# Audio tower: the causal mask of the experts' scores written by 32x32 tile matmuls instead of 32x128 ones

### Which function is being tuned?

```python
q = jnp.einsum('bnsd,neod->bneso', sx, wq)        # d = 16
k = jnp.einsum('bnsd,nod->bnso', sx, wk)
causal = jnp.where(jnp.tril(jnp.ones((s, s), bool)), 0.0, -jnp.inf).astype(x.dtype)
scores = jnp.einsum('bnesd,bntd->bnest', q, k) * d ** 0.5 + causal
att = jax.nn.softmax(scores, axis=-1)
```

### Which lines change?

In `score3` the one matmul of a head that gave the mask for all four batch rows (32 rows by 128 columns of the array) becomes four, one for each batch row, each on a tile of 32x32. The operands, the streamed columns (4 experts x 32 keys = 128) and the PSUM locations written are the same together. A step has 16 mask matmuls instead of 4.

```diff
                 for n in range(NH):
                     rows = slice(32 * n, 32 * n + 32)
-                    pe.matmul(S3(j, bank)[:, n, :, QB * j:w], causA[rows, :, :].rearrange("p b t -> p (b t)"), causB[rows, :, :],
-                              start=True, stop=False, skip_group_check=True)
+                    for b in range(4):
+                        pe.matmul(S3(j, bank)[QB * b:QB * b + QB, n, :, QB * j:w], causA[rows, b, :], causB[rows, :, :],
+                                  start=True, stop=False, skip_group_check=True)
                 for n in range(NH):
                     rows = slice(32 * n, 32 * n + 32)
                     for b in range(4):
```

### What does the profiler show before the change?

The page is one execution under the profiler, slowest core; times in us unless marked ns, Lnnn a source line. Parts: engine busy times, 40 slices in busy tenths (PEclk is TensorE's granted clock), DMA queues, the critical chain, the costliest instruction groups (busy, mean ns, idle before and its releaser), DMA issues.

```text
span 992.3 us, 39594 instructions
## 1 busy us (share of the span) xinstructions
PE 914.0 (92%) x16320; PEld 613.4 (62%) x16320; DVE 815.1 (82%) x1884; ACT 732.1 (74%) x2759; POOL 718.3 (72%) x1055
## 2 busy tenths in 40 slices
PE   4798999999999999999999999999999999999841
PEld 3365666666676666666666666666666666556630
DVE  3446677879898898989898888989899888889877
ACT  0565788887888888878888888878878788885520
POOL 2333234577888787887888787888888788879893
PEclk9777999999999999999999999999999999999975
DMA  7301111110110111111111011111100000000000
GB/s 198 104 7 35 41 41 41 41 41 10 45 42 16 36 44 45 45 44 45 44 45 32 19 43 45 44 45 45 45 13 11 10 12 13 14 13 15 16 8 17
DMA packets 40931, 36.48 MB, mean 37 GB/s; under 512 B 27312, under 2 KB 30512, under 8 KB 40752
## 3 DMA queue, kind: packets, MB, share of 16 engines
q1 hardware_dynamic: 40406, 33.91, 12.3%
q10 hardware_dynamic: 250, 0.05, 0.0%
q0 software_dynamic: 96, 0.00, 0.0%
HBM read 25.08 MB, written 3.08 MB: 28 GB/s over the span
## 4 chain that ended last, share of the span: by engine, by line
PE 74%; ACT 16%; DVE 6%; issue 1%; DMA 1%; POOL 1%; POOLq 0%; DVEq 0%
ACT pu L1119 13%; PE psum L778 10%; PE psum L804 8%; PE psum L699 7%; PE psum L727 6%; PE psum L681 5%; PE psum L689 5%; PE psum L763 5%; PE psum L610 4%; PE psum L623 3%; PE psum L631 3%; PE psum L707 2%; PE psum L797 2%; PE psum L817 2%; PE psum L793 2%; PE psum L813 2%
## 5 line engine op out<-in xcount | busy, mean ns | idle before, releaser
L1119 ACT ACTIVATE pu<-psum,mx 128x94 f32<-128x94 f32 x768 | 247.5, 367 | 15.1 <-DVE mx L1398 14.0
L1119 ACT ACTIVATION_READ_ACCUMULATOR pu<-psum,mx 128x1 f32 x768 | 180.1, 235 | 0.0
L474 POOL TENSOR_TENSOR pu<-pu,pr 128x752 f32<-128x752 f32 x96 | 138.4, 1444 | 34.7 <-DVE pr L1402 34.6
L1398 DVE TENSOR_REDUCE mx<-psum 128x8 f32<-128x752 f32 x96 | 90.0, 938 | 89.2 <-PE psum L689 85.1
L1162 ACT ACTIVATE pT<-psum 96x512 f32<-96x512 f32 (+1 forms) x224 | 131.2, 600 | 35.9 <-PE psum L778 32.2
L508 POOL TENSOR_TENSOR st<-st,neg_half 128x12 f32<-128x12 f32 x64 | 145.9, 2280 | 5.0
L778 PE MATMUL psum<-ident_w,pu 128*96 128x128 f32 (+1 forms) x896 | 134.9, 281 | 13.5 <-ACT pu L1119 7.6
L778 PEld LDWEIGHTS psum<-ident_w,pu 128*96 128x96 f32 (+1 forms) x896 | 101.2, 137 | 41.3 <-issue 17.8
L1427 DVE TENSOR_REDUCE mx<-psum 128x16 f32<-128x1536 f32 (+2 forms) x96 | 116.5, 1213 | 12.1 <-PE psum L763 12.1
L1430 DVE TENSOR_TENSOR pu<-psum,mx 128x1536 f32<-128x1536 f32 (+2 forms) x96 | 117.6, 1225 | 3.3
L804 PEld LDWEIGHTS psum<-gx,ct 128*128 128x128 f32 x768 | 94.0, 193 | 13.0 <-issue 12.8
(11 more groups left out here) (184 smaller groups left out, 2158.6 us busy)
## 6 DMA issues: line engine op xcount, KB each, us to landing
xs<-in_x SPq DMA_DIRECT2D x64, 375.0 KB, 3.7
vb<-va SPq DMA_DIRECT2D x32, 128.0 KB, 2.2
out_h<-ho SPq DMA_DIRECT2D x126, 16.0 KB, 1.4
out_h<-ho SPq DMA_DIRECT2D x126, 7.5 KB, 1.4
vc<-va SPq DMA_DIRECT2D x96, 16.0 KB, 2.3
gx<-in_L_ffn_gate_w SPq DMA_DIRECT2D x16, 0.2 KB
fc<-in_L_ffn_fc_w SPq DMA_DIRECT2D x12, 1.0 KB
fc<-in_L_ffn_fc_b SPq DMA_DIRECT2D x12, 0.1 KB
```

The lines of the kernel that those rows point to most:

```text
L474: pool.tensor_tensor(p, p, bcast(pr[:, j, :, :].rearrange("p a b -> p (a b)"), 2, NTOK), ALU.mult).then_inc(at_normed, 1)
L1119: ins = act.activation(pu[:, j, par, hp, 0:NTOK], psum[:, (low, high)[par], NTOK * hp:NTOK * hp + NTOK], ACT.Exp, bias=mx[:, j, par, hp:hp ...
```

### What were the times without the change?

| | |
|---|---|
| measured time | 991.62 us (989.71 to 997.84) |
| span of the profiled execution | 992.3 us |
| TensorE matmul busy | 914.0 us, 92% of the span |
| TensorE weight load busy | 613.4 us, 62% |
| VectorE busy | 815.1 us, 82% |
| ScalarE busy | 732.1 us, 74% |
| GpSimd busy | 718.3 us, 72% |
| chain that ended last | PE 74%, ACT 16%, DVE 6% |

### What happened to the run time?

The kernel now needs 0.57% more time.

The changed kernel took 997.94 us against 992.77 us for the kernel before in the same series (15 runs each): the ratio is 1.0057, with a 95% interval of 1.0045 to 1.0069. It is slower, by about 5.2 us.

The account below looks back on a forecast made before the run. TensorE was taken to bound the kernel. Per step 0.16 - 0.11 = 0.05 us saved, over 96 steps 5 us, giving 986.5 us, between 980 and 995, with chance 0.66 for within 1%.

Parts of the forecast that it names:

- The bound: Mid-kernel: TensorE busy 98.66 and 99.32 us of 100, so a scores step's gain or loss should reach the end nearly whole.
- The change of tile shape: Between masks and scores: 0.105 us of the masks' 0.16 us looked like a drain between 32x128 and 32x32, which goes away.
- The price of issuing the masks: Head of each step: small tiles start 6 to 7 ns apart, so sixteen masks take about 0.11 us before the first score.
- The step that failed: Scores behind the masks: same order of tiles in masks and scores, so the scores' own stagger should not grow.
- The way to the other side: Masks in each step: 13 ns per weight load and matmul, masks 0.21 us, 0.05 us more per step, about 996.5 us.

### Why was the prediction wrong?

The prediction was 986.5 us, a gain of 5 us, with a range up to 995; the kernel took 997.94 us, 5.2 us more than before.

**The main cause.** A step of the scores puts more instructions on TensorE than it starts at once. Sixteen masks on small tiles (32 instructions with their weight loads) and the first eight float32 scores (32 more) make 64. The ninth score then waits until the first mask has finished, and starts 254 ns after the step began, 27 ns after that mask's record ends; the last eight come 16.6 ns apart instead of 6.7. That adds 199 ns to the scores of each step. Three runs carry this. With the masks of one head only (8 instructions) the stall sat at the fifteenth score, where 8 + 14 x 4 makes 64, and the step took 597 ns, exactly as with the four wide masks. With no masks (64 instructions in all) there was none, and the step took 431 ns. With sixteen masks of a quarter of the columns, the first mask ended 41 ns earlier and the stall 40 ns earlier (the step took 657 ns instead of 697). The Trainium skill, TensorE: Matmul & The Clock Gate, in its Part 1 on the array's architecture, says that TensorE's queue holds 64 entries. The stalls agree with that number in every one of these runs; they can't tell 64 instructions from 32 matmuls, since each matmul came with a weight load, and the weight load of the ninth score starts with the burst while its matmul waits. The count and the release by the oldest matmul are measured; that a full instruction queue is behind them is the reading that fits, and it is not shown.

**The bound was right, its strength was not.** The prediction said that TensorE bounds the middle of the kernel and that a change there would reach the end nearly whole. Steps that took longer on TensorE did lengthen the kernel. But of 300 ns that the three steps of a quad lost, 87 to 91 ns came back at eight transposes that wait for ScalarE (1,101 to 1,014 ns in one half of the quads of mid-kernel, 1,522 to about 1,431 in the other), and a quad grew by 0.21 us. Over 96 steps the loss is 96 x 0.10 = 9.6 us; 5.2 us were measured. With no masks at all the steps gave 32 x 0.47 = 15 us, and 7.8 us arrived. A busy share of 99% did not show this wait. Thirty-two quads at 0.21 us would still be 6.7 us. In the two profiled executions, whose spans differ by 3.9 us (992.3 and 996.2 us), the quads behind the fill of the pipeline (its first 114 to 116 us) did take 5.5 us more; the fill took 1.6 us less, as one quad in it went from 33.73 to 31.45 us with TensorE's mean granted clock at 0.89 of the full one in place of 0.80. Why the clock differed is open, with one profiled execution of each kernel: it was 0.80 with no masks and with four wide ones, 0.84 with four small ones, 0.89 with eight, and 0.89, 0.89 and 1.00 with sixteen, so the masks may have a part in it.

**The change of tile shape was right.** The prediction took 0.105 us of the masks' 0.16 us for a drain between the shapes 32x128 and 32x32, and said that the change removes it. The first score came 66 ns after the first mask instead of 165 ns, a gain of 0.10 us where 0.05 us had been forecast. With the count of masks equal the shape is worth more: behind four 32x32 masks the first score came 40 ns after the first mask, behind four 32x128 masks 165 ns. The Trainium skill, TensorEngine Tiling (Array Packing), under Key Properties, says that a change of tiling mode drains TensorE; the 125 ns between these two agree with it.

**The price of issuing the masks was wrong.** In the prediction sixteen masks were to take 0.11 us, at 6 to 7 ns each, before the first score. They started 3.3 ns apart, within 50 ns, and the first score started at 66 ns, while the record of the first mask runs to 227 ns. The 6.7 ns are what a float32 record takes here; a bfloat16 mask took half.

**The step that failed** is the sentence that the scores' own stagger should not grow because the order of tiles stays the same, which put that growth at nothing. The stage of the scores grew by 198 to 199 ns in each step, for the reason above. Together: 99 ns gained, 199 ns lost, 100 ns more in each step. Changing the order of the scores, so that all four heads are served first, left the stall at the ninth score and the step at 697 ns: it is the count that matters, not which tile comes when.

The signs stood in the trace of the kernel before. The prediction read 6 to 7 ns from a burst of 64 small-tile records and stopped short of its middle. The timeline of the kernel before goes on:

```profile
506.74 0.24 PE L797 MATMUL psum<-pT,va 64*32 64x64 f32 x1
...
506.97 0.22 PE L797 MATMUL psum<-pT,va 64*32 64x64 f32 x1
506.98 0.22 PE L797 MATMUL psum<-pT,vb 64*32 64x64 f32 x1
507.00 0.27 PE L797 MATMUL psum<-pT,va 64*32 64x64 f32 x2
507.07 0.24 PE L797 MATMUL psum<-pT,vb 64*32 64x64 f32 x1
507.08 0.24 PE L797 MATMUL psum<-pT,va 64*32 64x64 f32 x1
507.10 0.24 PE L797 MATMUL psum<-pT,vb 64*32 64x64 f32 x1
507.12 0.24 PE L797 MATMUL psum<-pT,va 64*32 64x64 f32 x1
```

The row at 506.98 is the 32nd record of that stage, which with the weight loads makes 64 instructions. There the fast burst ends. The next matmul starts at 507.00, about 0.02 us after the end of the first one (506.74 and 0.24), and from 507.07 on, matmuls start some 17 ns apart.

**The way to the other side** that the prediction named, 13 ns for each weight load and matmul and so 996.5 us, came near the time by luck. It charged the masks for 0.21 us; the masks were quick, and the scores behind them paid.

### What carries over to other kernels?

Where a stage issues many small-tile matmuls at once, count instructions, weight loads and the halves of float32 matmuls included: 64 came out in a burst here (32 matmuls with their weight loads), and what lay beyond waited for the oldest matmul to finish and then ran at less than half the pace. Splitting a matmul to avoid a change of tile shape (a gain of 0.10 us at the head of a step here) pays only if the burst still fits; sixteen masks in place of four cost 0.20 us in the scores behind them. And a stage time read from a burst holds only for a burst of that length.

### What did the runs show of the hardware?

Bfloat16 matmuls on sixteen different 32x32 tiles started 3.3 ns apart, float32 ones 6.7 ns apart for each half. Where the oldest matmul of a burst was still running, 32 matmuls with their weight loads started, the next one only 26 to 28 ns after the end of the oldest one's record, and further float32 matmuls 16.6 ns apart, 4.15 ns for each of their four instructions. Four masks on 32x32 tiles cost as much as four on 32x128 tiles (597 ns for the step either way), though for different reasons: the change of tile shape ahead of the scores in one case and the stall after 64 instructions in the other. In the fill of the pipeline one and the same quad took 28.90, 31.45 and 33.73 us at a mean granted clock of 1.00, 0.89 and 0.80.
